# A decoder's mixer layer: beta's product, the weight scalings, statistics and powers placed in the experts' stage ahead of it, and z and h made by ScalarE

## The chip, the cores and the metric

The kernel runs on one core of one Trainium2 chip. The metric is the device time of one execution in microseconds (us); lower is better. A core has TensorE (PE; its weight loads are shown apart as PEld), VectorE (DVE), ScalarE (ACT), GpSimd (POOL) and SyncE (SP, which issues DMAs here). Each engine runs its own queue in order and waits on semaphores for the others.

## What is computed

Two decoder layers over `x` of 32 x 64 tokens by 256 features, each with a self-attention part, a cross-attention part and a feed-forward part, every one fed by a layer norm and added to `x`. The change concerns the third part of layer 0 (a mixture of 32 experts) and the first part of layer 1 (here called the mixer). Cut to the mixer, the reference is:

```python
x = x + _L0_ffn_ref(_layernorm(x), ...)          # experts
x = x + _L1_attn_ref(_layernorm(x), ...)         # mixer

def _L1_attn_ref(X, W_in, b_in, W_out, b_out, gamma, beta):
    Xn = _layernorm(X, gamma, beta)              # a second layer norm
    QKV = Xn @ W_in + b_in
    Q, K, V = jnp.split(QKV, 3, axis=-1)
    K = _rotary(K, ROT_DIM)
    V = _rotary(V, ROT_DIM)
    A = jnp.sum(_cos_sim(K) * _cos_sim(V), axis=-2)
    A = 0.5 * A + 0.5
    Y = A[:, None, :] * Q
    return (Y @ W_out + b_out) + X
```

The outer layer norm of a tile is called z in the kernel, the inner one (without gamma and beta) h. Gamma is multiplied into the rows of `W_in`; beta's part, `beta @ W_in`, is added to `b_in`; the factor 0.5 is multiplied into `W_out`.

## The kernel before, in words

`x` stays in SBUF as `X`: 2048 tokens in 16 tiles of 128 (NT = 16), in NG = 4 groups of TG = 4 tiles. The parts run one after the other, each in a block of its own, with a barrier of all engines between blocks. The code within a block is written per engine; the order on every engine is written out by hand.

**Experts** (`layer0_experts`, L1720 on). For each group of 512 tokens, 24 chunks n (FC = 24) of 128 hidden units. On PE, `up(n)` (L1856, 12 matmuls) is followed by `down(n - 2)` (L1865, 12 matmuls). On ACT, `gate` (L1946) takes the silu and `high` (L1951) rounds the hidden values; on DVE, `hidden(n)` (L2027, L2031) makes them; on POOL, `low` (L1825) makes their remainder, which `down` waits for. After every fourth chunk DVE also quantises a piece of weights for a later part (L130 to L149). In all groups but the last, the next group's norm, routing and weights are made in between. At the end of a group DVE adds the result to `X` (L2057).

**Mixer** (`layer1_mixer`, L2071 on). Its weights are in SBUF since the start of the experts' block (`mixer_w`, semaphore `here`). At its start DVE computes mean and variance of the first four tiles (`tile_stats`, L414 and L417), copies beta (L2319), waits for PE to multiply it with `W_in` (L2207), adds the product to `b_in` (L2323), scales `W_in` and `W_out` (L2325, L2327), and waits for POOL's powers (`deviations`: L423, L425, L2143, L2145, which give 1 / sqrt(variance) and the same for h). Then it makes z and h of the first two tiles (`norm_x`, L2335 and L2339) and the statistics of the other twelve tiles; POOL makes their powers in between (`deviations(1, ...)`).

Per tile k, with two buffers for most things:

- PE: `turn_h` (L2216) transposes h, `project` (L2224) makes q, k, v, `sum_up` (L2230), `turn_y` (L2236), `output` (L2243). In the loop a step is: `sum_up(k)`, `project(k + 2)`, `turn_y(k)`, `turn_h(k + 3)`, `output(k)`.
- ACT: `bring_y(k)` (L2289), `bring_h(k + 3)` (L2275), `squares(k + 2)` (L2283).
- DVE: `gate(k)` (L2366), `products(k + 1)` (L2351 to L2361), `bias(k + 2)` (L2344, L2345), `norm_x(k + 4)` (L2335, drain, L2339), `add(k)` (L2372).
- POOL: `sine` (L2156) and `norms` (L2164, L2166) of k + 2, `residual(k + 3)` (L2172, L2174), which adds z and the output bias to `X`.

The z buffer of a tile is free again when `residual` has run (`zbs`), its h buffer when PE has transposed it (`hTs`).

Of the kernel before, what the change touches and what calls it, by code (L numbers as in the profile page):

```python
# [30 lines left out]
P = 128  # L31
NT = B * S // P
TG = 4
# [241 lines left out]
class MixerWeights:  # L275
# [6 lines left out]
    def place(self, sc):  # L282
# [4 lines left out]
        self.gb = sc.sb("m1_gb", [P, 2, C])  # L287

# [1431 lines left out]
def layer0_experts(nc, top, T, X, K, w13, w2, mixer_w, quant_w, loaded, ctx_loaded, att):  # L1720
# [9 lines left out]
    with Scope(nc, top) as sc:  # L1730
# [64 lines left out]
        q_blk = sc.sb("moe_q_blk", [P, 2, QN // MXB])  # L1795

        with nc.Block() as block:
# [15 lines left out]
            def _(pool):  # L1813
# [14 lines left out]
                pool.drain()  # L1828
# [12 lines left out]
            def _(pe):  # L1841
# [44 lines left out]

                def begin(it):
# [3 lines left out]
                def experts(it):  # L1891

                    more = not last(it)
                    for n in range(1, FC + 1):
# [81 lines left out]
            def _(dve):  # L1976
# [94 lines left out]
def layer1_mixer(nc, top, T, X, K, mixer_w, att):  # L2071
# [5 lines left out]
    with Scope(nc, top) as sc:  # L2077
# [5 lines left out]
        beta = sc.sb("m1_beta", [P, C, P])  # L2083
        cst = sc.sb("m1_cst", [P, 2, NT])
        st = sc.sb("m1_st", [P, NT, 6])
        mv = sc.sb("m1_mv", [P, NT, 2])
        rstd = sc.sb("m1_rstd", [P, 3, NT])
# [21 lines left out]
        folded = s("folded")  # L2109
        biased = s("biased")  # L2110
# [19 lines left out]
        with nc.Block() as block:  # L2130
            @block.gpsimd
            def _(pool):
                pool.memset(cst[:, 0, :], -0.5)
                pool.memset(cst[:, 1, :], 1e-5)
                pool.drain()
                def deviations(n, some):

                    half, eps = cst[:, 0, some], cst[:, 1, some]
                    r, r2, r3 = (rstd[:, n_, some] for n_ in range(3))
                    pool.wait_ge(stats, n + 1)  # L2140
                    power(pool, r, mv[:, some, 1], eps, half)
                    pool.drain()
                    pool.tensor_tensor(r2, r, r, ALU.mult)  # L2143
                    pool.drain()
                    pool.tensor_tensor(r2, r2, mv[:, some, 1], ALU.mult)  # L2145
                    pool.drain()
                    power(pool, r3, r2, eps, half).then_inc(rstds, 1)

                deviations(0, slice(0, TG))

# [42 lines left out]

                for it in range(NP - 2):
                    steps(it)
                steps(NP - 2)
# [783 lines left out]
```

## Time and profile before

| what | us |
|---|---|
| median of 3 runs | 1382.85 (1376.93 to 1398.58) |
| the profiled execution | 1380.0 |
| its span on the core | 1378.2 |
| PE busy | 1177.5 (85%) |
| DVE busy | 881.4 (64%) |
| ACT busy | 593.0 (43%) |
| POOL busy | 480.3 (35%) |

The span runs from the first to the last instruction of the profiled execution; 1.8 us of the execution's time lie around it. Busy shares are means over all parts of the kernel, and the parts have different limits; so the stretches around the change are read by themselves: the experts' groups (631 to 1012 us), the start of the mixer (1016 to 1044 us) and its loop (1044 to 1121 us).

### The profile page before, as it was taken

How to read it: one execution, taken by the hardware profiler on the slowest of the kernel's cores; microseconds unless marked ns; L12 is line 12 of the kernel's file. 1: busy time of each engine (PE TensorE's matmuls, PEld its weight loads, DVE VectorE, ACT ScalarE, POOL GpSimd, SP SyncE). 2: the span in 40 equal slices, each digit the busy share in tenths (PEclk: the TensorE clock that was granted, in tenths of full speed). 3: DMA queues.
4: the chain of work that ended last, by engine and by line, in shares of the span. 5: the costliest groups of instructions: out<-in, count | busy, mean ns of one | idle time of the engine just before them, and what ended most of it. 6: DMA issues, size and time to landing. Idle time of an engine off the chain costs nothing. (4 is left out here: it accounts for less than half of the span.)

```text
span 1378.2 us, 24469 instructions
## 1 busy us (share of the span) xinstructions
PE 1177.5 (85%) x9264; PEld 755.0 (55%) x9272; DVE 881.4 (64%) x1683; ACT 593.0 (43%) x1085; POOL 480.3 (35%) x450
## 2 busy tenths in 40 slices
PE   4688877899998799968999999999967968888766
PEld 2455554565664577745656656666635635555443
DVE  2788874425521466746667667666667977676795
ACT  2577764435431356632333323332312335555543
POOL 4666660022122100002233223233326663342686
PEclk9799996999999599978999999999989999998999
DMA  4113000000000122234222122222200000000000
GB/s 141 35 32 71 1 2 1 1 1 1 1 1 0 35 70 70 70 119 133 58 75 69 54 72 70 56 78 70 69 1 1 1 1 1 2 2 2 1 31 31
DMA packets 53208, 52.72 MB, mean 38 GB/s; under 512 B 26778, under 2 KB 38884, under 8 KB 53092
## 3 DMA queue, kind: packets, MB, share of 16 engines
q1 hardware_dynamic: 52344, 50.90, 12.4%
q8 instruction: 74, 1.21, 0.4%
q10 hardware_dynamic: 748, 0.26, 0.1%
q14 instruction: 42, 0.34, 0.1%
HBM read 48.79 MB, written 2.36 MB: 37 GB/s over the span
## 5 line engine op out<-in xcount | busy, mean ns | idle before, releaser
L1825 POOL TENSOR_TENSOR moe_h_low<-moe_hid,moe_h_high 128x512 f16<-128x512 f32 x96 | 111.8, 1164 | 283.8 <-ACT moe_h_high L1951 283.8
L1951 ACT ACTIVATE moe_h_high<-moe_hid 128x512 f16<-128x512 f32 x96 | 60.5, 630 | 240.6 <-DVE moe_hid L2031 240.6
L2027 DVE SCALAR_TENSOR_TENSOR moe_tmp<-moe_slot_ps,moe_sg 128x512 f32<-128x512 f32 x96 | 66.0, 688 | 96.5 <-ACT moe_sg L1946 48.2
L1856 PE MATMUL moe_slot_ps<-moe_z_high,w_high 128*128 128x512 f16 x384 | 115.2, 382 | 0.6 <-DVE moe_tmp L2027 0.5
L1856 PE MATMUL moe_slot_ps<-moe_z_high,w_low 128*128 128x512 f16 x384 | 114.7, 380 | 0.0
L1856 PE MATMUL moe_slot_ps<-moe_z_low,w_high 128*128 128x512 f16 x384 | 114.7, 380 | 0.0
L1865 PE MATMUL moe_out_ps<-w_high,moe_h_high 128*128 128x256 f16 x384 | 104.7, 273 | 1.0 <-POOL moe_h_low L1825 1.0
L1865 PE MATMUL moe_out_ps<-w_low,moe_h_high 128*128 128x256 f16 x384 | 104.7, 273 | 0.0
L1865 PE MATMUL moe_out_ps<-w_high,moe_h_low 128*128 128x256 f16 x384 | 104.7, 273 | 0.0
L425 POOL TENSOR_TENSOR rr<-rr,cst 128x32 f32<-128x32 f32 x16 | 87.2, 5449 | 2.6 <-issue 0.5
L2031 DVE TENSOR_TENSOR moe_hid<-moe_tmp,moe_spread 128x512 f32<-128x512 f32 x96 | 66.5, 692 | 16.0 <-issue 9.0
L2553 PEld LDWEIGHTS g_out_ps<-g_vk,g_probT 128*64 128x64 f32 x1024 | 34.9, 146 | 54.3 <-ACT g_probT L2617 52.6
L1856 PEld LDWEIGHTS moe_slot_ps<-moe_z_high,w_low 128*128 128x128 f16 x384 | 37.8, 98 | 45.9 <-issue 1.1
L1946 ACT ACTIVATE moe_sg<-moe_slot_ps 128x512 f32<-128x512 f32 x96 | 56.1, 584 | 15.8 <-PE moe_slot_ps L1856 15.7
L1856 PEld LDWEIGHTS moe_slot_ps<-moe_z_low,w_high 128*128 128x128 f16 x384 | 37.7, 98 | 45.6 <-issue 0.5
L2612 ACT ACTIVATE g_prob<-g_prob 128x1024 f32<-128x1024 f32 x32 | 33.8, 1057 | 61.2 <-DVE g_prob L2673 61.2
L2670 DVE TENSOR_REDUCE g_best<-g_score_ps 128x16 f32<-128x1024 f32 x32 | 39.0, 1220 | 31.8 <-PE g_score_ps L2535 31.8
L2553 PE MATMUL g_out_ps<-g_vk,g_probT 128*64 128x18 f32 x1024 | 38.1, 218 | 23.6 <-ACT g_probT L2617 23.4
L1206 ACT ACTIVATE f_sil<-f_chunk_ps 128x512 f32<-128x512 f32 (+1 forms) x56 | 33.1, 592 | 56.4 <-PE f_chunk_ps L1170 35.1
L1856 PEld LDWEIGHTS moe_slot_ps<-moe_z_high,w_high 128*128 128x128 f16 x384 | 37.4, 99 | 27.9 <-DVE moe_tmp L2027 1.3
L1815 POOL MEMSET moe_cst<- 128x4 f32 x1 | 0.1, 107 | 149.0 <-POOLq L1418 149.0
L1865 PEld LDWEIGHTS moe_out_ps<-w_high,moe_h_high 128*128 128x128 f16 x384 | 37.6, 98 | 16.4 <-POOL moe_h_low L1825 2.7
(378 smaller groups left out, 3041.1 us busy)
## 6 DMA issues: line engine op xcount, KB each, us to landing
moe_spread<-moe_routes SPq DMA_DIRECT2D x64, 192.0 KB, 2.7
moe_spread<-moe_routes SPq DMA_DIRECT2D x64, 128.0 KB, 2.8
moe_spread<-moe_routes SPq DMA_DIRECT2D x64, 64.0 KB, 2.5
x_up_raw<-in_L_ffn_w_dram SPq DMA_DIRECT2D x16, 192.0 KB, 3.0
x_up_raw<-in_L_ffn_v_dram SPq DMA_DIRECT2D x16, 192.0 KB, 3.5
x_down_raw<-in_L_ffn_w_dram SPq DMA_DIRECT2D x8, 384.0 KB, 3.3
X<-in_x_dram SPq DMA_DIRECT2D x4, 512.0 KB, 9.4
feed_raw<-in_L_attn_mem_w_dram SPq DMA_DIRECT2D x4, 512.0 KB, 6.5
```

The costliest lines, as they stand in the source:

```text
L425: return pool.tensor_tensor(out, out, half, ALU.pow)
L1206: act.activation(sil[0:rows, n % 2, :], chunk_ps[0:rows, b, :], ACT.Silu, scale=1 / W_SCALE).then_inc(curved, 1)
L1825: pool.tensor_tensor(h_low[:, b, :], hid[:, b, :], h_high[:, b, :], ALU.subtract).then_inc(lows, 1)
L1856: i = nc.tensor.matmul(slot_ps[:, b, x, :], ws[:, c, x, chunk_at(n)], zs[:, it % 2, c, :], start=k == 0, stop=k == 3 * C - 1)
L1865: i = nc.tensor.matmul(out_ps[:, j, :], hs[:, b, j * P:(j + 1) * P], ws[:, bass.ds(n, 1), :].rearrange("p a d -> p (a d)"), start=first an ...
L1946: act.activation(sg[:, sb, :], slot_ps[:, sb, 0, :], ACT.Silu, scale=1 / W_SCALE).then_inc(silu, 1)
L1951: act.activation(h_high[:, n % 2, :], hid[:, n % 2, :], ACT.Copy).then_inc(highs, 1)
L2027: dve.scalar_tensor_tensor(tmp[:, b, :], slot_ps[:, b, 1, :], H_SCALE / W_SCALE, sg[:, b, :], ALU.mult, ALU.mult).then_inc(taken, 1)
L2031: dve.tensor_tensor(hid[:, b, :], tmp[:, b, :], spread[:, m % RING, :], ALU.mult).then_inc(fed, 1)
L2553: i = nc.tensor.matmul(out_ps[half, hp * 2 * W:(hp + 1) * 2 * W], probT[:, u % 2, hp, half], vk[:, it * PT + u // 2, pair, b, :, :].rearra ...
L2612: act.activation(prob[:, u % 2, :], prob[:, u % 2, :], ACT.Exp, scale=GD ** -0.5).then_inc(exped, 1)
L2670: dve.tensor_reduce(best[:, u % 2, :], score, AX.X, ALU.max)
```

## The change

What depended only on weights is moved from the start of the mixer into the experts' last group: DVE copies beta after chunk 1, PE multiplies it with `W_in` ahead of `up(4)` (into the experts' `aux_ps`, which that group does not use otherwise), DVE adds the product to `b_in` after chunk 8, scales `W_in` after chunks 10 and 12 and `W_out` after chunk 13. The mixer's statistics of group g are made by DVE in the experts' group g + 1 (chunks 5 and 6), and POOL makes the powers there in two halves (`first_power` after chunk 8, `second_power` after chunk 10). Only the last group's four tiles are left for the mixer: DVE makes their statistics at its start, POOL their powers after its first and second pair of tiles. The powers now also give minus mean times 1 / sqrt(variance), so that z and h are each one ACT instruction from `X` with a scale and a bias per token; `norm_x(k + 4)` stands last in ACT's step. Where other parts count on the same semaphores, their counts are raised by two. The core of the diff:

```diff
+    def first_power(self, pool, stats, n, some):
+        r, r2 = self.rstd[:, 0, some], self.rstd[:, 4, some]
+        pool.wait_ge(stats, n)
+        power(pool, r, self.mv[:, some, 1], self.cst[:, 1, some], self.cst[:, 0, some])
+        pool.drain()
+        pool.tensor_tensor(r2, r, r, ALU.mult)
+        pool.drain()
+        pool.tensor_tensor(r2, r2, self.mv[:, some, 1], ALU.mult)
+        pool.drain()
+
+    def second_power(self, pool, some, rstds):
+        r, nr, rh, nrh, r2 = (self.rstd[:, n, some] for n in range(5))
+        pool.tensor_tensor(nr, self.mv[:, some, 0], self.cst[:, 2, some], ALU.mult)
+        power(pool, rh, r2, self.cst[:, 1, some], self.cst[:, 0, some])
+        pool.drain()
+        pool.tensor_tensor(nr, nr, r, ALU.mult)
+        pool.drain()
+        pool.tensor_tensor(nrh, nr, rh, ALU.mult)
+        pool.tensor_tensor(rh, rh, r, ALU.mult).then_inc(rstds, 1)
...
@@ experts, POOL
                         if n == 1 and not last(it):
                             deviations(it + 1)
+                        of = slice((it - 1) * TG, it * TG)
+                        if it and n == 8:
+                            mixer_w.first_power(pool, late_stats, it, of)
+                        if it and n == 10:
+                            mixer_w.second_power(pool, of, late_rstds)
...
@@ experts, PE
+                def turn_beta():
+                    pe.wait_ge(folded, 1)
+                    pe.wait_ge(wt_in, NG)
+                    for a, n in ((0, 512), (512, 256)):
+                        for c in range(C):
+                            i = nc.tensor.matmul(aux_ps[:, a // 512, 0:n], beta[:, c, :], mixer_w.win[:, c, a:a + n], start=c == 0, stop=c == C - 1)
+                    i.then_inc(biased, 1)
...
+                        if not more and n == 4:
+                            turn_beta()
...
@@ experts, DVE
+                def fold(n):
+                    win, wout, b_in, gb = mixer_w.win, mixer_w.wout, mixer_w.b_in, mixer_w.gb
+                    if n == 1:
+                        dve.wait_ge(mixer_w.here, 16 * 6)
+                        for c in range(C):
+                            i = dve.tensor_copy(beta[:, c, :], gb[:, 1, c:c + 1].broadcast_to([P, P]))
+                        i.then_inc(folded, 1)
+                    if n == 8:
+                        dve.wait_ge(biased, 1)
+                        for a, m in ((0, 512), (512, 256)):
+                            dve.tensor_tensor(b_in[:, a:a + m], b_in[:, a:a + m], aux_ps[:, a // 512, 0:m], ALU.add)
+                    if n in (10, 12):
+                        c = (n - 10) // 2
+                        dve.tensor_scalar(win[:, c, :], win[:, c, :], gb[:, 0, c:c + 1], None, ALU.mult)
+                    if n == 13:
+                        dve.tensor_scalar(wout[:, :, :], wout[:, :, :], 0.5, None, ALU.mult)
...
+                        if it and n == 5:
+                            for t in range((it - 1) * TG, it * TG):
+                                dve.bn_stats(mixer_w.st[:, t, :], Xt[:, t, :])
+                        if it and n == 6:
+                            for t in range((it - 1) * TG, it * TG):
+                                i = dve.bn_aggr(mixer_w.mv[:, t, :], mixer_w.st[:, t, :])
+                            i.then_inc(late_stats, 1)
+                        if not more:
+                            fold(n)
...
@@ mixer, POOL
-                deviations(0, slice(0, TG))
...
-                    if k == 0:
-                        deviations(1, slice(TG, NT))
...
                 for it in range(NP - 2):
                     steps(it)
+                    if it == 0:
+                        mixer_w.first_power(pool, stats, NG, rest)
+                    if it == 1:
+                        mixer_w.second_power(pool, rest, rstds)
...
@@ mixer, ACT
+                def norm_x(it, k, first=False):
+                    t = it * PT + k
+                    if t % TG == 0:
+                        act.wait_ge(rstds, t // TG + 1)
+                    if not first:
+                        act.wait_ge(zbs, count(it, PT, k - 2))
+                        act.wait_ge(hTs, count(it, PT, k - 2))
+                    for n, to in ((0, z), (2, h)):
+                        i = act.activation(to[:, k % 2, :], Xt[:, t, :], ACT.Identity, scale=rstd[:, n, t:t + 1], bias=rstd[:, n + 1, t:t + 1])
+                    i.then_inc(hready, 1)
...
+                        if n_of(it, k, 4):
+                            norm_x(it, k + 4)
...
@@ mixer, DVE
-                tile_stats(dve, Xt, st, mv, range(TG)).then_inc(stats, 1)
...
-                dve.wait_ge(rstds, 1)
...
+                tile_stats(dve, Xt, st, mv, range(NT - TG, NT)).then_inc(stats, 1)
...
-                norm_x(0, 0, True)
-                norm_x(0, 1, True)
-                tile_stats(dve, Xt, st, mv, range(TG, NT)).then_inc(stats, 1)
                 bias(0, 0)
                 bias(0, 1)
-                norm_x(0, 2)
                 products(0, 0, True)
-                norm_x(0, 3)
-                dve.wait_ge(rstds, 2)
...
-                        if n_of(it, k, 4):
-                            norm_x(it, k + 4)
                         add(it, k)
```

PE's queue at the seam between the experts and the mixer, before (`moe_` are the experts' tiles, `m_` the mixer's; `moe_out_ps` is written by `down`, `m_beta` holds beta, `m_h_ps` is written by `turn_h`, `m_qkv_ps` by `project`):

```order
L1865 MATMUL moe_out_ps<-w_high,moe_h_low 128x256
L1797 UNCONDITIONAL_BRANCH
L2199 UNCONDITIONAL_BRANCH
L2207 MATMUL m_qkv_ps<-m_win,m_beta 128x512 x2
L2207 MATMUL m_qkv_ps<-m_win,m_beta 128x256 x2
L2216 MATMUL m_h_ps<-tab,m_h 128x128 x4
L2224 MATMUL m_qkv_ps<-m_win,m_hT 128x512 x2
```

and in the change, in the last group between `down(1)` and `up(4)`:

```order
L1905 MATMUL moe_out_ps<-w_high,moe_h_low 128x256
L1932 MATMUL moe_aux_ps<-m_win,moe_beta 128x512 x2
L1932 MATMUL moe_aux_ps<-m_win,moe_beta 128x256 x2
L1896 MATMUL moe_slot_ps<-moe_z_high,w_high 128x512 x2
L1896 MATMUL moe_slot_ps<-moe_z_high,w_low 128x512 x2
```

The four matmuls with beta have moved ahead of the last group's fifth chunk; the mixer's queue on PE now begins with the transposes of h.

DVE's queue at the start of the mixer, before (`m_mv` holds mean and variance, `m_win` and `m_wout` the weights):

```order
L414 BN_STATS m_st<-X 128x6 x4
L417 BN_AGGR m_mv<-m_st 128x2 x4
L2319 COPY m_beta<-m_gb 128x128 x2
L2323 TENSOR_TENSOR m_b_in<-m_b_in,m_qkv_ps 128x512
L2323 TENSOR_TENSOR m_b_in<-m_b_in,m_qkv_ps 128x256
L2325 TENSOR_SCALAR m_win<-m_win,m_gb 128x768 x2
L2327 TENSOR_SCALAR m_wout<-m_wout 128x512
L2335 TENSOR_SCALAR m_z<-X,m_mv,m_rstd 128x256
L2339 TENSOR_SCALAR m_h<-m_z,m_rstd 128x256
```

and in the change:

```order
L446 BN_STATS m_st<-X 128x6 x4
L449 BN_AGGR m_mv<-m_st 128x2 x4
L2387 TENSOR_TENSOR m_qkv<-m_qkv_ps,m_b_in 128x512
L2388 TENSOR_TENSOR m_qkv<-m_qkv_ps,m_b_in 128x256
L2387 TENSOR_TENSOR m_qkv<-m_qkv_ps,m_b_in 128x512
L2388 TENSOR_TENSOR m_qkv<-m_qkv_ps,m_b_in 128x256
L2394 TENSOR_TENSOR m_rc<-m_qkv,tab 128x256
```

DVE's first work for a tile is now `bias`; nothing that the first h waits for stands in its queue.

ACT's queue at the start of the mixer and in the loop's first step, before (`m_hT` is written by `bring_h`, `m_sq` by `squares`, `m_yT` by `bring_y`):

```order
L2275 ACTIVATE m_hT<-m_h_ps 128x256 x2
L2283 ACTIVATE m_sq,m_ss<-m_qkv 128x256 x4
L2275 ACTIVATE m_hT<-m_h_ps 128x256
L2289 ACTIVATE m_yT<-m_y_ps 128x256
L2275 ACTIVATE m_hT<-m_h_ps 128x256
L2283 ACTIVATE m_sq,m_ss<-m_qkv 128x256 x2
```

and in the change:

```order
L2348 ACTIVATE m_z<-X,m_rstd 128x256
L2348 ACTIVATE m_h<-X,m_rstd 128x256
L2348 ACTIVATE m_z<-X,m_rstd 128x256
L2348 ACTIVATE m_h<-X,m_rstd 128x256
L2324 ACTIVATE m_hT<-m_h_ps 128x256 x2
...
L2338 ACTIVATE m_yT<-m_y_ps 128x256
L2324 ACTIVATE m_hT<-m_h_ps 128x256
L2332 ACTIVATE m_sq,m_ss<-m_qkv 128x256 x2
L2348 ACTIVATE m_z<-X,m_rstd 128x256
L2348 ACTIVATE m_h<-X,m_rstd 128x256
L2338 ACTIVATE m_yT<-m_y_ps 128x256
```

Two tiles' z and h stand ahead of the first transposed h, and in each step a z and an h stand between `squares` and the next tile's `bring_y`.

## Rows read from the trace of the kernel before

**Rows 1.** Busy time by stretch: PE, PEld, DVE, ACT, POOL (instructions), PE clock, DMA.
```profile
631.00:1012.00 381.00, 380.50 (x2365) 231.41 (x2364) 256.10 (x547) 125.55 (x209) 114.11 (x101) 1.00 0.22 67
...
1016.00:1044.00 28.00, 13.61 (x31) 6.90 (x32) 16.79 (x55) 2.96 (x11) 12.48 (x21) 0.74 0.00 0
1044.00:1110.00 66.00, 62.69 (x237) 40.62 (x238) 60.47 (x129) 19.46 (x74) 40.40 (x66) 0.98 0.00 1
```

**Rows 2.** Timeline of DVE from the experts' end to the first h (start, us).
```profile
1016.04 1.21 DVE L2057 SCALAR_TENSOR_TENSOR X<-moe_out_ps,X 128x1024 f32<-128x1024 f32 x1
1017.91 1.41 DVE L414 BATCH_NORM_STATS2 m_st<-X 128x6 f32<-128x256 f32 x4 [0.66 <-PEq L1797]
1019.39 0.38 DVE L417 BATCH_NORM_AGGREGATE m_mv<-m_st 128x2 f32<-128x6 f32 x4
...
1025.60 1.02 DVE L2323 TENSOR_TENSOR m_b_in<-m_b_in,m_qkv_ps 128x512 f32<-128x512 f32 x2 [5.58 <-PE m_qkv_ps L2207]
...
1028.11 0.41 DVE L2335 TENSOR_SCALAR m_z<-X,m_mv,m_rstd 128x256 f32<-128x256 f32 x1
1028.60 0.35 DVE L2339 TENSOR_SCALAR m_h<-m_z,m_rstd 128x256 f32<-128x256 f32 x1
```

**Rows 3.** Timeline of PE at the mixer's start.
```profile
1020.07 5.49 PE L2207 MATMUL m_qkv_ps<-m_win,m_beta 128*128 128x512 f32 x8 [5.26 <-DVE m_beta L2319]
...
1030.54 6.61 PE L2224 MATMUL m_qkv_ps<-m_win,m_hT 128*128 128x512 f32 x16
...
1043.81 1.22 PE L2230 MATMUL m_sum_ps<-m_prod,tab 128*128 128x256 f32 x2 [4.35 <-DVE m_prod L2361]
```

**Rows 4.** Timeline of DVE between the first projections and the first sum.
```profile
1029.92 4.00 DVE L414 BATCH_NORM_STATS2 m_st<-X 128x6 f32<-128x256 f32 x12
...
1037.80 0.41 DVE L2345 TENSOR_TENSOR m_qkv<-m_qkv_ps,m_b_in 128x256 f32<-128x256 f32 x1
...
1039.06 0.43 DVE L2351 TENSOR_TENSOR m_rc<-m_qkv,tab 128x256 f32<-128x256 f32 x1
1041.81 0.42 DVE L2354 TENSOR_TENSOR m_rc<-m_rc,m_rs 128x256 f32<-128x256 f32 x1 [2.33 <-POOL m_rs L2156]
```

**Rows 5.** Timeline of DVE in the mixer's loop, norm_x of two tiles.
```profile
1064.80 0.40 DVE L2335 TENSOR_SCALAR m_z<-X,m_mv,m_rstd 128x256 f32<-128x256 f32 x1
1065.28 0.66 DVE L2339 TENSOR_SCALAR m_h<-m_z,m_rstd 128x256 f32<-128x256 f32 x1
...
1069.83 0.40 DVE L2335 TENSOR_SCALAR m_z<-X,m_mv,m_rstd 128x256 f32<-128x256 f32 x1
```

**Rows 6.** Timeline of PE in the mixer's loop, and its last sum but one.
```profile
1064.70 0.59 PE L2230 MATMUL m_sum_ps<-m_prod,tab 128*128 128x256 f32 x2
1065.13 2.74 PE L2224 MATMUL m_qkv_ps<-m_win,m_hT 128*128 128x512 f32 x8
...
1069.53 0.59 PE L2230 MATMUL m_sum_ps<-m_prod,tab 128*128 128x256 f32 x2
...
1114.27 0.59 PE L2230 MATMUL m_sum_ps<-m_prod,tab 128*128 128x256 f32 x2
```

**Rows 7.** The line on ACT that has the same form elsewhere, by shape.
```profile
L2601 ACT ACTIVATE g_z<-X,g_rstd 128x256 f32<-128x256 f32 x16 | 9.3, 589 | 0.6 <-POOL g_rstd L2458 0.6
```

**Rows 8.** Busy time and granted clock (the third number from the end), beta's product.
```profile
1021.00:1022.00 1.00, 1.00 (x3) 0.40 (x2) 0.00 (x0) 0.00 (x0) 0.62 (x3) 0.50 0.00 0
```

**Rows 9.** Timeline of POOL: an expert chunk behind a quantised piece; the first powers.
```profile
956.03 1.16 POOL L1825 TENSOR_TENSOR moe_h_low<-moe_hid,moe_h_high 128x512 f16<-128x512 f32 x1 [5.16 <-ACT moe_h_high L1951]
...
1019.85 0.22 POOL L423 TENSOR_TENSOR m_rstd<-m_mv,m_cst 128x4 f32<-128x4 f32 x1 [2.10 <-DVE m_mv L417]
...
1022.39 1.01 POOL L425 TENSOR_TENSOR m_rstd<-m_rstd,m_cst 128x4 f32<-128x4 f32 x1
```

**Rows 10.** Timeline of PE: the `down` of that chunk begins.
```profile
958.87 0.27 PE L1865 MATMUL moe_out_ps<-w_high,moe_h_high 128*128 128x256 f16 x1
```

**Rows 11.** Timeline of ACT in the mixer's loop.
```profile
1068.13 0.38 ACT L2289 ACTIVATE m_yT<-m_y_ps 128x256 f32<-128x256 f32 x1 [2.31 <-PE m_y_ps L2236]
```

More of the change, by code:

```diff
@@ L287, in place, with constants @@
         self.gb = sc.sb("m1_gb", [P, 2, C])
+        self.cst = sc.sb("m1_cst", [P, 3, NT])
+        self.st = sc.sb("m1_st", [P, NT, 6])
+        self.mv = sc.sb("m1_mv", [P, NT, 2])
+        self.rstd = sc.sb("m1_rstd", [P, 5, NT])
+    def constants(self, pool):
+        pool.memset(self.cst[:, 0, :], -0.5)
+        pool.memset(self.cst[:, 1, :], 1e-5)
+        pool.memset(self.cst[:, 2, :], -1.0)
+        pool.drain()
[14 more added lines that the diff above has]
+        pool.tensor_tensor(nr, nr, r, ALU.mult)
+        pool.drain()
+        pool.tensor_tensor(nrh, nr, rh, ALU.mult)
+        pool.tensor_tensor(rh, rh, r, ALU.mult).then_inc(rstds, 1)
     def load(self, nc, sp):
@@ L1795, in layer0_experts @@
         q_blk = sc.sb("moe_q_blk", [P, 2, QN // MXB])
+        beta = sc.sb("moe_beta", [P, C, P])
+        late_stats, late_rstds = att.late_stats, att.late_rstds
+        folded, biased = s("folded"), s("biased")
         with nc.Block() as block:
@@ L1827, in _ @@
                 deviations(0)
-                pool.drain()
+                mixer_w.constants(pool)
                 def experts(it):
@@ L2132, in _ @@
             def _(pool):
[L2133 to L2147, printed above, removed]
-                deviations(0, slice(0, TG))
                 def sine(it, k, first=False):
@@ L2203, in _ @@
                 pe.sem_inc(outs, 2)
-                pe.wait_ge(folded, 1)
-                for a, n in ((0, 512), (512, 256)):
-                    for c in range(C):
-                        i = nc.tensor.matmul(qkv_ps[:, 0, a // 512, 0:n], beta[:, c, :], win[:, c, a:a + n], start=c == 0, stop=c == C - 1)
-                i.then_inc(biased, 1)
-                pe.wait_ge(folded, 2)
                 def turn_h(it, k, first=False):
@@ L2295, in _ @@
                 bring_h(0, 2)
+                norm_x(0, 3)
                 def steps(it):
@@ L2315, in _ @@
                 dve.sem_inc(added, 1)
-                tile_stats(dve, Xt, st, mv, range(TG)).then_inc(stats, 1)
-                dve.wait_ge(weights, 16 * 6)
-                for c in range(C):
-                    i = dve.tensor_copy(beta[:, c, :], gb[:, 1, c:c + 1].broadcast_to([P, P]))
-                i.then_inc(folded, 1)
-                dve.wait_ge(biased, 1)
-                for a, n in ((0, 512), (512, 256)):
-                    dve.tensor_tensor(b_in[:, a:a + n], b_in[:, a:a + n], qkv_ps[:, 0, a // 512, 0:n], ALU.add)
-                for c in range(C):
-                    dve.tensor_scalar(win[:, c, :], win[:, c, :], gb[:, 0, c:c + 1], None, ALU.mult)
-                dve.tensor_scalar(wout[:, :, :], wout[:, :, :], 0.5, None, ALU.mult).then_inc(folded, 1)
-                dve.drain()
-                dve.wait_ge(rstds, 1)
-                def norm_x(it, k, first=False):
-                    t = it * PT + k
-                    if not first:
-                        dve.wait_ge(zbs, count(it, PT, k - 2))
-                    dve.tensor_scalar(z[:, k % 2:k % 2 + 1, :], tile_at(Xt, t), tile_at(mv, t)[:, 0, 0:1], tile_at(rstd[:, 0, :], t), ALU.subtract, ALU.mult)
-                    dve.drain()
-                    if not first:
-                        dve.wait_ge(hTs, count(it, PT, k - 2))
-                    dve.tensor_scalar(h[:, k % 2, :], z[:, k % 2, :], tile_at(rstd[:, 2, :], t), None, ALU.mult).then_inc(hready, 1)
+                tile_stats(dve, Xt, st, mv, range(NT - TG, NT)).then_inc(stats, 1)
                 def bias(it, k):
@@ L2792, in steps @@
                         if it == 0 and p == 0:
-                            qz.deviations(pool, stats, 6, slice(3 * TG, NT), rstds)
+                            qz.deviations(pool, stats, 8, slice(3 * TG, NT), rstds)
                             qz.relative(pool, unit(0, 1), 1)
@@ L2895, in norm_x @@
                         act.wait_ge(rels, unit(g - 2, 0))
-                        act.wait_ge(rstds, g + 3)
+                        act.wait_ge(rstds, g + 5)
                     i = qz.norm_tile(act, Xt, g * TG + j)
```

20 lines of the change are left out of this document (9 added, 11 removed).

## Prediction

> **What bounds the kernel now.** I read the page for the shares first, then the busy time by stretch, since the change touches two stages with different limits. In the experts' groups PE is busy 380.5 of 381 us at full clock, DVE 256, POOL 114 [rows 1]: whatever is put on PE there is paid whole, and what goes to DVE or POOL is paid only if it makes PE wait. At the mixer's start (1016 to 1044 us) PE is busy for half of the stretch and ACT for a tenth; in the loop PE has 62.7 of 66 us and DVE 60.5, ACT 19.5 [rows 1].
>
> The timelines say who waits at the start. `X` of the last expert group is complete at 1016.04 + 1.21 = 1017.25; the first h is ready at 1028.60 + 0.35 = 1028.95 [rows 2]. In the 11.7 us between, DVE makes statistics, waits 5.58 us for beta's product on PE and scales the weights [rows 2]. That product takes 5.49 us [rows 3], as PE had been idle and ran at half of its clock, 1.2 of 2.4 GHz [rows 8]; the loop's eight matmul records of the same shapes take 2.74 [rows 6]. The first two projections end at 1030.54 + 6.61 = 1037.15, but the first sum comes at 1043.81, 6.66 later, after 4.35 us of waiting for DVE [rows 3]: DVE did the statistics of twelve tiles (4.00), then waited 2.33 for POOL, whose queue held twelve tiles' powers ahead of `sine` [rows 4].
>
> In the loop two engines run almost level. DVE's z comes every 1069.83 - 1064.80 = 5.03 us, of which 1065.28 + 0.66 - 1064.80 = 1.14 is `norm_x` [rows 5]; PE's sum comes every 1069.53 - 1064.70 = 4.83 us [rows 6]. DVE is slightly the slower.
>
> **The change part by part.** The sum is made against the profiled execution: 1380.0 us, of which 1378.2 are span. It lies 2.85 below the median of the three runs (1382.85) and within them.
>
> 1. *Beta's product on PE in the last group.* Four matmuls, eight records, at full clock: 2.74 by the loop's row [rows 6]. Nothing hides it there, so **+2.7**. If the clock were down it would be 5.49, but it is 1.00 through the groups.
>
> 2. *DVE's and POOL's work in the groups.* DVE gets 1.41 + 0.38 = 1.8 us of statistics in each of three groups, and in the last 1.02 for `b_in` and some 1.9 for the copies and scalings (1025.60 + 1.02 to 1028.11 is 1.5, beta's copy about 0.4) [rows 2]. POOL's first powers were six instructions from 1019.85 to 1022.39 + 1.01, that is 3.55 us [rows 9]; now there are ten, so I estimate 5 us a group, in halves of about 2.2 and 2.8. What covers it: the chunk behind a quantised piece is the latest of all; its `low` ends at 956.03 + 1.16 = 957.19 [rows 9] and its `down` starts at 958.87 [rows 10], 1.7 us of margin. The added pieces stand behind other chunks, one to a chunk, and POOL sits idle 5.16 us ahead of such a `low`. Behind POOL's `first_power` stands `low(9)`, for which PE's `down(9)` waits; behind `fold` stands `hidden` of the next chunk. Between **0** and, if all of it showed, 3 x 1.8 + 2.9 = 8 us for DVE or 3 x 5 = 15 for POOL; I take 0, because the row that is nearest shows a margin left in the worst chunk.
>
> 3. *From complete X to the first h.* ACT needs the barrier (DVE's first instruction came 0.66 after `X` [rows 2]; I take 0.5) and two activations. The same form from SBUF with a scale and a bias per token takes 589 ns [rows 7]; 1.1 to 1.2 for the pair, their waits being met, as the powers of group 0 were made two groups before. 1.6 instead of 11.7: **-10.1**. What then is late is `bring_h(0)`, which stands behind z and h of tile 1 in ACT's queue: h to first projection was 1030.54 - 1028.95 = 1.6 and becomes about 1.9, **+0.3**.
>
> 4. *The first two projections.* 6.61 in the row, part of it at the lower clock. PE will have been idle about 4 us before the first transposes, as it was before beta's product, which ran wholly at 0.50 [rows 8]. Ends: both at full clock 5.5 (2 x 2.74), both at half 11.0 (2 x 5.49). I keep 6.6, the row nearest in place: **0**, from -1.1 to +4.4.
>
> 5. *Projection to first sum.* `bias(1)` ends 1037.80 + 0.41 - 1037.15 = 1.1 after the projections; `products(0)` then takes 0.5 for its first product and 1043.81 - 1041.81 = 2.0 from the second on [rows 3, 4]. With no statistics, no `norm_x` and no long powers between: 3.6 instead of 6.66, **-3.1**. `sine(0)` and `norms(0)` need only `bias(0)`, one projection earlier, so they are done. If POOL were still late, this term would shrink to 0.
>
> 6. *The loop.* 1.14 of 5.03 leaves DVE, so PE's 4.83 becomes the pace. From the first sum to the fifteenth, 14 steps, it took 1114.27 - 1043.81 = 70.46; 14 x 4.83 is 67.6, 2.8 less. But the first steps run at the lower clock (the first sum takes 1.22, later ones 0.59 [rows 3, 6]), and PE still has a gap ahead of them. Ends -2.8 and 0; I take **-1.2**.
>
> 7. *ACT in the loop.* Its 19.46 us in 66 [rows 1] are 1.5 a tile (66 / 5.03 = 13.1 tiles); 1.1 more makes 2.6 of 4.83. Its order matters more: a z and an h now stand ahead of `bring_y`, for which PE's `output` waits. In a step the projection ends 1065.13 + 2.74 - 1064.70 = 3.2 after the sum [rows 6], `bias` 1.0 later, all of ACT's old work 1.5, z and h 1.1: 6.8 at the latest. The next `bring_y` is due 1068.13 - 1064.70 + 4.83 = 8.3 after [rows 6, 11]. 1.5 us are to spare: **0**. The powers of the last four tiles delay POOL by 2.2 and 2.8 once each, and it is busy 40 of 66 us: 0.
>
> The page "ScalarE: Activation LUTs" of the Trainium skill, section "Rules for kernel authors", says to use VectorE and not ScalarE for additions and multiplications. The rows agree that nothing is gained per instruction: 1.1 to 1.2 on ACT against 1.14 on DVE with its drain. By that rule z and h would stay on DVE and the loop's term would be 0, which gives 1369.8 in the sum below; by the rows of the loop the engine that has room counts, and it is -1.2.
>
> Sum: 2.7 + 0 - 10.1 + 0.3 + 0 - 3.1 - 1.2 + 0 = -11.4, so 1380.0 - 11.4 = **1368.6 us**. About 0.8%, less than the 2% that a measurement of this kernel can tell from no change.
>
> **The rivals.**
>
> - *PE's clock stays up* over the seam: -1.1 in item 4, another -1.6 in item 6: 1365.9. For it: PE's gap shrinks from 5.26 us and two further pauses to about 4 and 3.5. Against: half clock after a gap hardly longer [rows 8].
> - *PE's clock stays down* for both projections and the first steps: +4.4, and no gain in the loop (+1.2): 1374.2. For it: beta's product never came up in 5.49 us. Against: two tiles took 6.61, not 11.
> - *The experts wait.* POOL's powers hold up `low(9)` and `low(11)` and PE's `down` with them: all of item 2's 15 us in the worst case, 1383.6, slower than before. It decides once a piece makes a `low` more than its margin late, 1.7 us in the latest chunk, and exceeds 11.4 us in total. Against: 114 of 381 us busy on POOL.
> - *ACT sets the mixer's pace.* z and h make `bring_y` late in each step, PE waits at `output`. If the pair shows whole in the twelve tiles normed in the loop, 12 x 1.1 = 13.2: 1381.8, slower by 1.8. It decides where z and h end after `turn_y`, once the 1.5 us of item 7 are gone. Against: ACT has two thirds of the loop free.
> - *The start does not move*: something else in the barrier or POOL's first `residual` holds the first tile, half of items 3 and 5 lost: 1375.2. Against: `rstds` is long there, and no other operand of z comes late.
>
> **How the numbers follow.** Forecast 0.60; clock up 0.13, clock down 0.12, experts wait 0.05, ACT's pace 0.05, start not moved 0.05. The likeliest's own range, from the ends of the two PE terms, runs from 1366 to 1374. To hold the time 8 times in 10 against the runs' own spread (1376.93 to 1398.58 before) it is **1361 to 1380**: the low end a further 5 below the clock rival, the high end just short of the two slower rivals. No case reaches 2% (27.7 us) either way by itself; for what none of them holds I leave 0.02 faster and 0.03 slower, and 0.95 within.
>
> **What would show it.** In the changed profile: beta's product about 2.7 us long in the last group, with no new wait of PE for `moe_h_low` or `moe_tmp`; the first h on ACT about 1.6 us after DVE's last `X`; the first sum some 3.6 after the second projection, with `sine` not waited for; a loop of 4.8 us a tile on PE, DVE idle in it, and PE's waits for `m_yT` no longer than before. Wrong it would be if PE waits within the groups, if the loop goes above 5 us a tile, or if the first sum is less than 8 us earlier against the end of the experts.

## The result, and the profile after

The change takes 1380.16 us (median of 20 runs, 1375.93 to 1382.30); the kernel before, run beside it 20 times, 1387.67 (1376.93 to 1398.58). The ratio is 0.9945 with a 95% interval of 0.9929 to 0.9961: 7.6 us faster (5.4 to 9.9), within 2%. The forecast was 11.4 us less and 1368.6 in all, with a range up to 1380: the sign and the size class hold, the number came out 11.6 us higher and 0.16 us above the range. The profiled execution of the change took 1378.98 us, span 1377.2. Two executions of the experiments below, 4300.01 us with beta's product late and 2026.65 us of the kernel before beside the added matmuls, stand far apart from all others and are left out of medians and ratios.

First the steps of the prediction. The timeline of DVE at the seam between the experts and the mixer, in the change (start, us, engine, line, operation; in brackets the idle time before it and what ended it):

```profile
1018.93 1.22 DVE L2133 SCALAR_TENSOR_TENSOR X<-moe_out_ps,X 128x1024 f32<-128x1024 f32 x1
1020.81 1.40 DVE L446 BATCH_NORM_STATS2 m_st<-X 128x6 f32<-128x256 f32 x4 [0.66 <-PEq L1832]
```

The timeline of ACT, at the seam and in the loop:

```profile
1020.57 0.60 ACT L2348 ACTIVATE m_z<-X,m_rstd 128x256 f32<-128x256 f32 x1 [5.64 <-PEq L1832]
1021.08 0.58 ACT L2348 ACTIVATE m_h<-X,m_rstd 128x256 f32<-128x256 f32 x1
...
1060.09 0.59 ACT L2348 ACTIVATE m_z<-X,m_rstd 128x256 f32<-128x256 f32 x1
1060.58 0.59 ACT L2348 ACTIVATE m_h<-X,m_rstd 128x256 f32<-128x256 f32 x1
...
1063.27 0.38 ACT L2338 ACTIVATE m_yT<-m_y_ps 128x256 f32<-128x256 f32 x1 [2.10 <-PE m_y_ps L2285]
```

And that of PE, from the last expert group to the loop:

```profile
933.19 2.75 PE L1932 MATMUL moe_aux_ps<-m_win,moe_beta 128*128 128x512 f32 x8
...
1021.72 0.69 PE L2265 MATMUL m_h_ps<-tab,m_h 128*128 128x128 f32 x2 [4.02 <-ACT m_h L2348]
...
1023.51 7.01 PE L2273 MATMUL m_qkv_ps<-m_win,m_hT 128*128 128x512 f32 x16
...
1034.05 1.22 PE L2279 MATMUL m_sum_ps<-m_prod,tab 128*128 128x256 f32 x2 [3.31 <-DVE m_prod L2404]
...
1055.00 0.59 PE L2279 MATMUL m_sum_ps<-m_prod,tab 128*128 128x256 f32 x2
...
1059.84 0.59 PE L2279 MATMUL m_sum_ps<-m_prod,tab 128*128 128x256 f32 x2
```

`X` is complete at 1020.15 and the first h at 1021.66, 1.5 us later, where it was 11.7 [rows 2]. DVE's wait of 5.58 for beta's product is gone; the product stands in the last expert group and takes 2.75 instead of 5.49 [rows 3]. The first sum comes 3.53 us after the second projection instead of 6.66 [rows 3, 4]. In the loop the sums lie 4.84 us apart from the second to the fifteenth. Before, they did so only in the first half of the loop [rows 6]; DVE, whose z came every 5.03 [rows 5], fell behind, and from the eighth step or so PE's sums came at its pace:

```profile
1104.29 0.70 PE L2230 MATMUL m_sum_ps<-m_prod,tab 128*128 128x256 f32 x2
...
1109.33 0.70 PE L2230 MATMUL m_sum_ps<-m_prod,tab 128*128 128x256 f32 x2
```

So about half of the steps had 0.2 us to gain. z and h now stand on ACT, and `bring_y` still waits for PE (2.10), so they do not make it late.

The waits of PE in the change, from 626 to 1110 us (who waited, for whom, us, times, longest):

```profile
PE m_out_ps L2292 <- ACT m_yT L2338: 4.7, 16, 0.5
```

Before, the same wait came to 4.3 us in 15 times, the longest 0.5 too.

So the experts and the mixer went as forecast. The parts behind the mixer, which the change does not touch, did not stay as they were. Busy time by stretch of the change, as in [rows 1] (the third number from the end is PE's granted clock); the grouped attention that follows the mixer, then the rest:

```profile
1110.00:1272.00 162.00, 131.00 (x1624) 85.68 (x1624) 110.62 (x197) 86.57 (x110) 61.22 (x68) 0.84 0.01 2
1272.00:1377.00 105.00, 74.20 (x450) 42.90 (x456) 76.38 (x114) 49.29 (x64) 72.11 (x42) 0.86 0.06 21
```

The same two parts in the profile of before:

```profile
1121.00:1278.00 157.00, 123.20 (x1624) 83.00 (x1624) 110.56 (x196) 86.82 (x110) 61.57 (x68) 0.89 0.01 2
...
1278.00:1378.00 100.00, 67.94 (x448) 39.26 (x456) 76.37 (x114) 48.94 (x64) 71.68 (x42) 0.97 0.07 22
```

The numbers of instructions agree but for a few records, and DVE, ACT and POOL are busy for the same time. Only PE is not: 131.00 against 123.20 and 74.20 against 67.94, with a granted clock of 0.84 and 0.86 against 0.89 and 0.97. The clock has two levels, 1.2 and 2.4 GHz, so 2 x 162 x (1 - 0.84) = 52 us of the change's grouped part passed at the lower one, and 2 x 157 x (1 - 0.89) = 35 of before's. These two parts are 9.9 us longer in the change, and this is what the experiments had to explain. By stage:

| profile, us | first `up` to last `X` of the experts | to the mixer's last add | grouped part | rest | span |
|---|---|---|---|---|---|
| before | 389.1 | 104.5 | 157.0 | 100.7 | 1378.2 |
| the change | 391.4 | 90.7 | 162.3 | 105.3 | 1377.2 |

### The profile page after: what moved, and what is told of

It reads as the page before. It is cut to its first block and busy times, and to the rows that moved or that the text cites. A ratio compares the mean times of both kernels' runs of the same rounds, so it can differ in the third digit from the quotient of the medians.

```text
span 1377.2 us, 24511 instructions
## 1 busy us (share of the span) xinstructions
PE 1189.5 (86%) x9264; PEld 761.5 (55%) x9272; DVE 867.5 (63%) x1651; ACT 609.2 (44%) x1117; POOL 488.9 (35%) x479
## 5 line engine op out<-in xcount | busy, mean ns | idle before, releaser
L1905 PE MATMUL moe_out_ps<-w_high,moe_h_high 128*128 128x256 f16 x384 | 104.7, 273 | 1.0 <-POOL moe_h_low L1860 1.0
L1905 PE MATMUL moe_out_ps<-w_high,moe_h_low 128*128 128x256 f16 x384 | 104.7, 273 | 0.0
L1905 PE MATMUL moe_out_ps<-w_low,moe_h_high 128*128 128x256 f16 x384 | 104.7, 273 | 0.0
L1905 PEld LDWEIGHTS moe_out_ps<-w_high,moe_h_high 128*128 128x128 f16 x384 | 37.6, 98 | 16.4 <-POOL moe_h_low L1860 2.7
```

Source lines behind the costliest of these rows:

```text
L1905: i = nc.tensor.matmul(out_ps[:, j, :], hs[:, b, j * P:(j + 1) * P], ws[:, bass.ds(n, 1), :].rearrange("p a d -> p (a d)"), start=first an ...
```

## The experiments

Two theories for the missing gain. The first: the change does in the mixer what was forecast, and the profile of before that served as the base was a short one, since the parts behind the mixer take longer or shorter as PE's stretches at the lower clock fall. The rival: the change itself costs something there, by what it leaves behind (a later end of ACT or POOL, a buffer freed later), so that the loss goes with it.

**Both kernels once more**, unchanged.

> The kernel before, unchanged, profiled a second time. After the mixer (from PE's first g_score_ps to the last store) the first profile of before took 257 us with 41 us of PE at half clock, the profile of the change 267 us with 83 us. Theory A (the parts after the mixer are longer or shorter with the stretches that PE spends at half clock, which fall differently from execution to execution, and the first profile of before caught a short one): these parts take 262 to 270 us here, with clearly more than 41 us at half clock. Theory B (the change itself makes the later parts longer): again 257 us, and about 41 us at half clock.

> The change, unchanged, profiled a second time. Theory A: experts and mixer as in its first profile within 0.5 us; the parts after the mixer anywhere from 257 to 270 us, as the half-clock stretches fall. Theory B: 267 us again and 83 us at half clock.

Before took 1393.96 us (span 1392.2), the change 1377.56. The mixer repeats to 0.3 us: 104.8 and 90.6. The grouped part of before was 166.7 us instead of 157.0, and the rest 100.8. Its window:

```profile
1125.00:1292.00 167.00, 135.94 (x1624) 90.04 (x1624) 110.66 (x197) 87.28 (x110) 61.63 (x68) 0.82 0.01 2
```

Same instructions, 135.94 us of PE instead of 123.20, clock 0.82 instead of 0.89: with nothing changed, the part is 9.7 us longer. The base alone moved by more than the forecast gain. Another 3.8 us of the two spans' difference lie ahead of the experts, and this was no exception: the stages ahead of the experts' first `up` take 624.9 to 630.7 us in the profiles of this document, in both kernels. The change repeated 162.3 and 105.3 to the tenth, which the rival expects too; these two profiles do not decide.

**Both kernels without the two parts behind the mixer.** These two, and the three kernels after them, leave out the grouped attention and the quantised feed-forward and store `X` as it stands:

```diff
-                with Scope(nc, top) as end:
-                    quantised = Quantised(end, quant_w)
...
+                        for g in range(NG):
+                            sp.dma_start(tiles(out)[:, g * TG:(g + 1) * TG, :], X[:, g, :, :]).then_inc(stored, 16)
```

> Leaves out everything behind the mixer (the grouped attention and the quantised feed-forward of layer 1) and writes x as it stands there. It is the base for the next run. Both theories: the mixer's start and loop as in the whole kernel, first sum to fifteenth about 70.5 us.

> The change with the same parts left out. Theory A and B: 10.9 us faster than the cut kernel before (the prediction's sum was 11.4). Theory C (the mixer's gain is smaller in most executions than in the one profile, since its own clock varies): 7 to 8 us faster, as in the timed runs of the whole kernels.

1132.24 us (1129.74 to 1134.21) against 1120.83 (1118.09 to 1122.05), medians of four: 11.4 us less. That it is the forecast sum to the tenth is luck, as four runs of one kernel lie 4 us apart. The stages repeat better: experts and mixer together take 494.0 us in the one profile and 481.9 in the other, 12.1 less, and 493.6 and 482.1 in the first two profiles, 11.5 less. So the gain is there when the mixer ends, and the search goes on behind it.

**z and h on DVE again**, the rest of the change kept:

```diff
-                        i = act.activation(to[:, k % 2, :], Xt[:, t, :], ACT.Identity, scale=rstd[:, n, t:t + 1], bias=rstd[:, n + 1, t:t + 1])
+                    dve.tensor_scalar(z[:, k % 2:k % 2 + 1, :], tile_at(Xt, t), tile_at(mv, t)[:, 0, 0:1], tile_at(rstd[:, 0, :], t), ALU.subtract, ALU.mult)
...
+                    dve.tensor_scalar(h[:, k % 2, :], Xt[:, t, :], tile_at(mv, t)[:, 0, 0:1], tile_at(rstd[:, 2, :], t), ALU.subtract, ALU.mult).then_inc(hready, 1)
```

> The change with the parts behind the mixer left out, and with z and h made by DVE again (h from X in one instruction, so no drain between the two); beta's product, scalings, statistics and powers stay in the experts' groups. By the prediction's terms the start stays (the first h is ready after two instructions either way) and only the loop's term is given back: DVE's pace about 4.9 to 5.0 us a tile instead of PE's 4.83, 1 to 2 us slower than the cut change (1120.8), about 1122. Rival (additions and multiplications are dearer on ACT, so the move cost something): 1120.8 or less.

1123.1 us (1121.96 to 1126.08), 2.3 more than with ACT, the runs of the two overlapping; in the profiles the mixer is 4.1 longer (94.6 instead of 90.5). DVE's z in its loop:

```profile
1054.90 0.40 DVE L2371 TENSOR_SCALAR m_z<-X,m_mv,m_rstd 128x256 f32<-128x256 f32 x1
...
1059.93 0.40 DVE L2371 TENSOR_SCALAR m_z<-X,m_mv,m_rstd 128x256 f32<-128x256 f32 x1
```

5.03 us a tile, as before. PE's sums are 4.84 apart at first and 5.04 from the eighth step on, when they wait for DVE again. From the first sum to the last it takes 75.2 us instead of 72.5, of which 1.3 lie in those later steps and 1.0 in the first one, and the start is 1.4 longer: more is lost ahead of the loop than was expected.

**Beta's product and the scalings back at the mixer's start**: `turn_beta` and `fold` taken out of the experts, their operations put where before had them.

> The cut change with beta's copy and product and the scalings of the weights left at the mixer's start, the rest as in the change. By the prediction's terms the groups are 2.3 to 2.7 shorter, and the first projection waits for copy, product at half clock (5.5) and scalings (2.5), about 6 us later: 3 to 5 us slower than the cut change, about 1124.8. Rival (beta's product was hidden behind the statistics and powers and its move cost 2.7 for nothing): 2.3 us faster than the cut change, 1118.5.

1123.84 us (median of three runs, 1121.17 to 1125.19), 3.0 more. By the profiles the experts are 2.6 shorter (388.8 us) and the mixer 6.0 longer (96.5); DVE waits at the old place, less long than the 5.58 of [rows 2]: PE's product takes 4.11 us instead of 5.49. It begins after 3.52 us of idleness instead of 5.26, and its first part, up to about 1020 us, has a granted clock of 1.00:

```profile
1022.87 1.02 DVE L2365 TENSOR_TENSOR m_b_in<-m_b_in,m_qkv_ps 128x512 f32<-128x512 f32 x2 [4.20 <-PE m_qkv_ps L2233]
```

**All statistics and powers back in the mixer**: `first_power`, `second_power` and the `bn_stats` taken out of the groups, `tile_stats` of the first four and then of the other twelve tiles at the mixer's start.

> The cut change with statistics and powers of all sixteen tiles left at the mixer's start; beta's product and scalings stay in the last group, z and h on ACT. By the prediction's terms the first h waits for 1.8 of statistics and 5 of powers, some 7 us more, and sine waits for the powers of twelve tiles, 2 to 4 us more: 9 to 12 us slower than the cut change, about 1131. Rival (the powers in the groups made PE wait, so leaving them out gives the groups 1 us or more back): the experts' stage shorter by over 1 us against the change's 391.4.

1126.7 us (1124.53 to 1128.25), 5.9 more: less than expected. The timeline of POOL:

```profile
1030.25 0.72 POOL L2212 TENSOR_TENSOR m_zb<-m_z,m_b_out 128x256 f32<-128x256 f32 x1 [1.20 <-ACT m_h L2336]
...
1032.01 0.21 POOL L455 TENSOR_TENSOR m_rstd<-m_mv,m_cst 128x12 f32<-128x12 f32 x1 [0.18 <-issue]
...
1039.12 0.72 POOL L2196 TENSOR_TENSOR m_rs<-m_qkv,tab 128x256 f32<-128x256 f32 x1
```

The first h waits for the powers of four tiles, and the first sum comes 21.3 us after the last `X` began instead of 15.0. But the twelve tiles' powers, 7.1 us on POOL up to `sine`, lie beside the first two projections and add nothing there: PE's wait ahead of the first sum is 2.93, in the change 3.31. The experts take 391.7 us without the powers in their groups and 391.4 with them: item 2's 0 holds.

The three parts undone one by one cost 2.3, 3.0 and 5.9 by the medians, together 11.2. That this is near 11.4 shows no sum of independent parts: by the stages of the profiles (experts and mixer) they cost 4.1, 3.4 and 6.8, together 14.3, more than the 12.1 that all of them gain.

**Waiting at the end of the mixer.** If the change itself cost something behind the mixer, a wait that does no work should only add its length, in either kernel. DVE fills a free tile, after its last add, 2, 4, 6 or 8 times, 0.43 us each:

```diff
                 dve.drain()
+                for _ in range(4):
+                    dve.memset(prod[:, 0, :], 0.0)
+                    dve.drain()
```

> The change, whole, with four small memsets and drains on DVE at the end of the mixer (no work that the output needs), some 1 us. It only moves when the later parts begin. Theory A (the later parts' length follows from where PE's half-clock stretches fall against their work): grouped attention and the rest change by more than 1 us from 162.3 and 105.3. Theory B (their length belongs to the changed program): 162.3 and 105.3 again within 0.5, and the whole 1 us longer.

> The change with half the delay of the run before (two memsets and drains, about 0.9 us). Theory A: grouped attention somewhere between 157 and 172 us, not at 162.3 by rule, the rest between 100 and 106. Theory B: 162.3 and 105.3 within 0.5.

> The change with eight memsets and drains there. Phase theory: the rest 100.5 to 102 us if it now begins where the kernel before does, without the half-clock stretch of 17 us. Program theory: 104.5 to 105.5 again.

> The kernel before with the same four memsets and drains at the mixer's end, about 1.7 us. Theory A: grouped attention anywhere from 157 to 172 us and the rest anywhere from 100 to 106, as in the change. Theory B: the rest again 100.7, grouped attention not above 167.

> The kernel before with two memsets and drains at the mixer's end. Phase theory: the rest is 104 us or more in at least one of the delayed kernels before (e12, e14, e15). Program theory: 100.5 to 101.5 again.

> The kernel before with six memsets and drains there. Phase theory and program theory as in e14.

| kernel | fills | experts | mixer | grouped part | rest | time |
|---|---|---|---|---|---|---|
| change | 0 | 391.5 | 90.6 | 162.3 | 105.3 | 1377.56 |
| change | 2 | 391.4 | 90.5 | 161.0 | 104.7 | 1374.34 |
| change | 4 | 391.4 | 90.7 | 171.3 | 104.6 | 1386.66 |
| change | 8 | 391.4 | 90.6 | 161.5 | 100.8 | 1371.43 |
| before | 0 | 389.2 | 104.8 | 166.7 | 100.8 | 1393.96 |
| before | 2 | 389.2 | 106.3 | 164.6 | 101.3 | 1389.40 |
| before | 4 | 389.2 | 104.9 | 162.7 | 101.1 | 1387.23 |
| before | 6 | 389.2 | 104.8 | 162.3 | 105.0 | 1393.83 |

Each row is one profiled execution; the grouped part holds the fills. The mixer repeats within 0.3 us; in its one exception (106.3) the stretch from 1044 to 1066 us had a clock of 0.88, where the first profile has 0.94. The grouped part goes from 161.0 to 171.3 in the change, with no order in the number of fills; in the kernel before it goes from 162.3 to 166.7, and had 157.0 without fills in the first profile. The rest is 100.8 to 101.3 or 104.6 to 105.3. That long rest, which had stood only in the change, comes in the kernel before with six fills and goes from the change with eight. Windows of the rest, before with six fills:

```profile
1287.00:1392.00 105.00, 76.75 (x458) 44.57 (x464) 76.37 (x114) 49.68 (x64) 72.26 (x42) 0.84 0.06 21
```

and the change with eight:

```profile
1269.00:1369.00 100.00, 67.99 (x449) 39.22 (x456) 76.44 (x114) 49.37 (x64) 72.13 (x42) 0.97 0.06 22
```

Clock 0.84 and 0.97: the 105 us go with the lower clock, in either kernel, and not with the change. The rival falls for the rest; for the grouped part the added matmuls below decide. The fills are no pure shift, though: PE's idle time ahead of its first matmuls of the grouped part grows from 0.92 us to 2.63 with four fills, and these 16 matmuls then take 3.55 us instead of 1.94. Equal fills give differences from before to change of 0.6 us (four) and 15.1 (two), none gives 1.0 (the two profiles above) and 16.4: single executions of these kernels cannot be set against each other.

**PE kept busy in the grouped part.** If the lower clock makes the difference, taking it away must bring back the gain. Six matmuls of constants into a part of `out_ps` that is not read are put in each unit where PE waits for the probabilities, and the wait for `normed`, which frees `out_ps`, moves ahead of them:

```diff
+                    pe.wait_ge(normed, at(it, UN, u))
+                    for _ in range(6):
+                        nc.tensor.matmul(out_ps[:, 256:512], K["ident_b"], K["causal_b"][:, 0:4, :].rearrange("p a b -> p (a b)"), start=True, stop=True, skip_group_check=True)
                     pe.wait_ge(probT_in, at(it, UN, u + 1))
-                    pe.wait_ge(normed, at(it, UN, u))
```

> The kernel before, whole, with six matmuls of constants per half tile put into the grouped attention's loop on PE, where PE waits about 0.9 us for the transposed probabilities (they write columns of g_out_ps that nothing reads; 6 x 0.11 us at full clock). Theory A: they keep PE busy and so its clock up in the loop, the half-clock stretches behind the mixer shrink from 41 to 85 us to under 30, and the grouped attention takes about 155 us in every execution instead of 157 to 167. Rival (the pauses are not what lowers the clock, or the added work costs more than it saves): grouped attention of 165 us or more.

> The change with the same six matmuls. Theory A: grouped attention about 155 us as in the run above, so the two kernels differ by what the cut kernels showed, 11 to 12 us, with less than 1.5 us from the later parts. Theory B (the change itself makes the later parts longer): the later parts stay 3 us or more longer than in the run above, and the two differ by 8 us or less.

Before 1375.26 us (1374.56 to 1379.02), the change 1363.22 (1361.87 to 1364.51): 12.0 less, on the same chip. Against the plain kernel before, run beside them, the ratios are 0.9907 (0.9887 to 0.9926) and 0.9816 (0.9798 to 0.9834). The windows of the grouped part, before with the matmuls:

```profile
1121.00:1272.00 151.00, 136.09 (x1815) 91.77 (x1816) 110.77 (x197) 85.82 (x110) 60.97 (x67) 0.97 0.01 2
```

and the change with them:

```profile
1109.00:1260.00 151.00, 136.77 (x1816) 91.90 (x1816) 111.26 (x197) 85.91 (x110) 61.12 (x68) 0.97 0.01 2
```

192 matmuls more, the clock at 0.97, and both kernels take 151 us where they took 157 to 171. The rest is 101.9 and 100.9, so that the two kernels are within 1.5 us behind the mixer; experts and mixer differ by 11.6 (493.7 and 482.1). With the matmuls in it the change costs nothing behind the mixer. No run has the moved wait for `normed` alone. But without any added matmuls the windows of the grouped part are in the order of their clocks as well: 157 us at 0.89, 160 and 161 at 0.86, 161 at 0.85, 162 and 163 at 0.84, 165 and 167 at 0.82, 171 at 0.80.

The Trainium skill, "TensorE: Matmul & The Clock Gate", section "Terms", puts the penalty at half of the time that PE spends at half clock. By that the change would win half of 2 x 162 x 0.16 - 2 x 151 x 0.03 = 42.8 us, an estimate of 21.4; measured are 162.3 - 150.9 = 11.4. The measurement decides. Without added matmuls it is less than half too: the kernel before won 166.7 - 157.0 = 9.7 us between its two executions for 2 x 167 x 0.18 - 35 = 25 us less at the lower clock. A likely reason, which no run tests by itself: PE is busy for only 131.00 of the change's 162 us and waits for other engines in the rest, so a slower matmul in front of such a wait costs less than its length. The added matmuls may cost something besides.

**PE kept busy over the seam too.** The change with the six matmuls, and with twelve more behind the experts' last `down`, five ahead of the first `turn_h` and fourteen behind the third:

```diff
+                keep_busy(5)
...
+                keep_busy(14)
```

> The change with the six matmuls of constants of e10 and more of them where PE idles at the seam: 12 behind the last down of the experts, 5 ahead of the first transposes of the mixer, 14 ahead of the first sum (each 0.21 us at full clock; nothing reads their results). If half clock at the start costs what the prediction bounded, the two projections take 5.3 to 5.5 us instead of 7.0, the first sum and step lose nothing more, and the mixer is 2.5 to 4 us shorter than 90.7: about 1360. Rival (the added matmuls stand in the way of the first h's transposes or of the barrier, or the clock does not stay up): 1363 or more.

1358.76 us (1357.17 to 1360.19), ratio 0.9789 (0.9764 to 0.9814) to the kernel before beside it: the fastest version, some 21 us below the change. The timeline of PE:

```profile
1018.27 1.24 PE L2299 MATMUL m_y_ps<-causal_b,ident_b 128*128 128x512 bf16 x5 [0.62 <-PEq L1832]
...
1020.71 5.33 PE L2275 MATMUL m_qkv_ps<-m_win,m_hT 128*128 128x512 f32 x16
...
1029.57 0.70 PE L2281 MATMUL m_sum_ps<-m_prod,tab 128*128 128x256 f32 x2 [0.29 <-DVE m_prod L2412]
```

The granted clock is 1.00 from 1015 to 1035 us. The two projections take 5.33 instead of 7.01, the first step of the loop 4.94 instead of 6.45, and the mixer 87.3 instead of 90.7: that is the rival in which PE's clock stays up, forecast as 1.1 + 1.6 = 2.7 and measured as 3.4, but it needed the matmuls to come true.

## Why the prediction was off

The steps that moved work, each against its own number:

| step | forecast | measured |
|---|---|---|
| 1: beta's product in the last group | +2.7 | 2.75 long; experts +2.3 |
| 2: DVE's and POOL's work in the groups | 0 | 0 (391.4 with the statistics and powers, 391.7 without) |
| 3: `X` to first h; to the first projection | 1.6; 1.9 | 1.51; 1.85 |
| 4: first two projections | 6.6 | 7.01 |
| 5: projections to the first sum | 3.6 | 3.53 |
| 6: first to fifteenth sum | -1.2 | 70.46 to 69.30, -1.2 |
| 7: ACT in the loop | 0 | PE waits at most 0.5 for `m_yT` |
| sum, up to the mixer's end | -11.4 | -11.4 in the cut kernels; experts and mixer -11.5 to -12.1 in the profiles |

Item 4 was 0.4 too low and inside its bounds. Item 6 was a choice between two ends, and its reason held: the first step stays slow (6.39 us before, 6.45 in the change), and DVE leaves the pace. But the prediction read DVE as the slower engine of the whole loop; PE's sums were 4.83 apart in the first half already, and the gain lies in the last seven of the 14 steps, most of them 0.2 us shorter. With z and h back on DVE these are 5.04 again. There the rule of "ScalarE: Activation LUTs" in the Trainium skill, section "Rules for kernel authors", would have kept z and h on DVE; the runs put that 2.3 us behind by the medians and 4.1 by the mixer's length, so in this loop, where DVE is level with PE, the measurement decides against it.

The step that failed is the frame of the sum: "The sum is made against the profiled execution: 1380.0 us", with the remark that it lies 2.85 below the median. It has no term for the parts behind the mixer: it took for granted that they keep the length of this one execution and move up by what the mixer gains. Both halves missed.

The base: over 20 runs before's median is 1387.67, 7.7 above the profile used. That profile was among the short ones. Seven runs of the kernel before on one chip, with the mean granted clock of each:

| time, us | 1379.56 | 1380.50 | 1383.81 | 1387.09 | 1387.12 | 1389.93 | 1391.24 |
|---|---|---|---|---|---|---|---|
| clock | 0.934 | 0.932 | 0.928 | 0.922 | 0.921 | 0.918 | 0.916 |

In these seven the time follows the clock, and the profiled 1380.0 came with 0.934; from chip to chip the pairing shifts, as 1393.96 came with 0.921. The three runs given (1376.93 to 1398.58) and the clock of 0.89 in a part that is not PE-bound would have been reason to put less weight on one execution.

The rigid shift: of the 11.4 us won by the mixer's end, 7.6 (5.4 to 9.9) arrive. In the first pair of profiles the two parts behind the mixer went from 257.7 to 267.6 us with the lower clock and took back 9.9; in the second pair they were equal, 267.5 and 267.6. When PE is kept busy they agree within 1.5 and the difference is 12.0. So these parts stretch with the clock, and the change as such costs nothing there. That the 3.8 us between the medians are lost behind the mixer is the likely reading, but not shown stage by stage: only single executions were profiled, and they scatter by more than 3.8, ahead of the experts too. The rival with the experts waiting and the one with ACT's pace did not come; nor did the one in which the start does not move.

What stays open: why PE's clock falls where it does for a given start. The parts change from execution to execution and with the wait ahead of them, but in no order that I could turn into a forecast; so the 3.8 us could not have been worked out from one profile, only bounded: the profiles here put 257.7 to 275.9 us on the two parts. Nor is it settled why the plain kernel before has its shorter form in some executions and not in others.

## What to carry to other kernels

Before a change is summed against a profile, set that profile beside the other runs, by clock and by stage: here the stages with a granted clock below 1 had no constant length, and such a stage needs its own term in the range. To measure what an edit does at its place, compare the stages themselves, or cut the program off behind it: experts and mixer together gave 11.5 to 12.1 us and the cut kernels 11.4, where pairs of whole executions gave 1 to 16. And where PE waits much and its clock falls, a few useless matmuls in the waits can be worth more than the edit that was planned: about 17 us here, against 7.6.

## What was not expected of the hardware

Work without use made the program faster: 192 added matmuls took the change from about 1380 us to 1363.22. Eight fills on DVE at the mixer's end gave one execution of 1371.43, below the lowest of the plain change's 20 runs (1375.93); a single execution, so no more than a hint. The same instructions of the grouped part took 157.0 and 166.7 us in two executions of the unchanged kernel, with granted clocks of 0.89 and 0.82, and 151 at 0.97. The Trainium skill, "TensorE: Matmul & The Clock Gate", section "What's actually happening", says that the lower rate is the default and that activity lifts it; the two kernels with added matmuls agree, at 0.97 in the grouped part against 0.80 to 0.89 without them.
